# Single clears, a ring of six, and row halves for queries and values in a convolution, attention and expert kernel

## What was changed

- A clear is a copy of one block from DRAM to DRAM: block `NO_BLOCK` is written once from `filler` and waited for, and every other block is copied from it. The 13 clears of a pair become 13 steps, spread over SP's list; the 28 first ones go with them in turn 0, two or three to a step.
- The ring has 6 slots. Loads run 3 blocks ahead (`LEAD`) and wait for the store of the block three back. `EARLY` goes from 7 to 6. `queue_b` on DVE waits for the weights of one block later.
- `h_sb` has one buffer: gelu waits for the outputs of the block before, in the tail half by half.
- `qv` is computed per image: for each of 4 chunks of 112 tokens two matmuls of 64 rows, one on each row half of PE, against 128 columns, into one bank for each image. PE does both in the first of the two steps, when both banks are free. ACT and DVE empty a bank each time, 4 x 64 columns in place of 2 x 128.
- `qs` has one more wait, for DVE's own operation before.
- All slots are new, `SPAN` too. Slots that the text speaks of are in the diff.

```diff
-RING = 4
+RING = 6
+LEAD = 3
-EARLY, QUEUED = 7, 2
+EARLY, QUEUED = 6, 2
...
-SPAN = 688.6
+SPAN = 366.1
...
-    ("clear", ((),), 0, dict(sp=(67, 1.07))),
-    ("tx", GROUPS_OF_ROWS, 0, dict(pe=(36.9, 8.85), act=(32.1, 9.13))),
-    ("raw_free", ((0, 0), (0, 1), (1, 0), (1, 1)), 0, dict(sp=(96.1, 35.39))),
+    ("clear", tuple((k,) for k in range(OPENED)), 0, dict(sp=(5.9, 28.69))),
+    ("tx", GROUPS_OF_ROWS, 0, dict(pe=(2.8, 6.46), act=(6.4, 7.1))),
+    ("raw_free", ((0, 0), (0, 1), (1, 0), (1, 1)), 0, dict(sp=(33, 20.11))),
...
-    ("tok", ((),), 1, dict(sp=(-86.6, 3.41))),
-    ("yt", BATCHES, 1, dict(pe=(-27.6, 11.23), dve=(-2.5, 7.52))),
+    ("tok", ((),), 1, dict(sp=(-14.4, 4.08))),
+    ("yt", BATCHES, 1, dict(pe=(-2.6, 5.32), dve=(8.2, 4.78))),
...
-    ("k", BATCHES, 1, dict(pe=(195.5, 13.03), dve=(203.1, 11.31))),
-    ("qv", HALVES, 1, dict(pe=(198.2, 6.22), act=(200.3, 5.88), dve=(203.8, 5.97))),
+    ("k", BATCHES, 1, dict(pe=(99, 5.43), dve=(92.8, 6.24))),
+    ("qv", HALVES, 1, dict(pe=(103.5, 3.28), act=(112.5, 3.05), dve=(95.8, 4.38))),
...
-    ("route_c", ((),), 1, dict(dve=(698.8, 0.32))),
+    ("route_c", ((),), 1, dict(dve=(350.8, 1.05))),
...
-    ("sc", tuple((j,) for j in range(J)), 1, dict(pool=(817.9, 5))),
+    ("sc", tuple((j,) for j in range(J)), 1, dict(pool=(394.8, 2.88))),
...
-BLOCK_STEPS = (("b_h0", dict(pe=0, act=0.08)), ("b_ev", dict(act=0.08)), ("b_h1", dict(pe=0.39, act=0.41)),
-               ("b_xt", dict(pe=0.25, act=0.32)), ("b_y0", dict(pe=0.45)), ("b_yt", dict(pe=0.52, dve=0.57)),
-               ("b_ld", dict(sp=0.54)), ("b_y1", dict(pe=0.66)), ("b_sc", dict(pool=0.77)))
+BLOCK_STEPS = (("b_h0", dict(pe=0, act=0.18)), ("b_ev", dict(act=0.35)), ("b_h1", dict(pe=0.44, act=0.76)),
+               ("b_xt", dict(pe=0.18, act=0.56)), ("b_y0", dict(pe=0.52)), ("b_yt", dict(pe=0.63, dve=0.74)),
+               ("b_ld", dict(sp=0.07)), ("b_y1", dict(pe=0.92)), ("b_sc", dict(pool=0.97)))
...
-BLOCK_AT = (0, 72.2, 153.9, 213.5, 267.4, 301.6, 388.6, 413.3, 448.8, 522.3, 538, 653.6, 688.6)
+BLOCK_AT = (0, 32.7, 75.7, 106.6, 142.4, 153.3, 192.4, 208.2, 232.7, 268.3, 286.9, 341.9, 366.1)
...
-        h_sb = sb("h_sb", [128, 2, 2, 2, BLK])
+        h_sb = sb("h_sb", [128, 2, 2, BLK])
...
-                        clear(0, CLASSES)
-                        clear(NO_BLOCK, 1)
-                    clear(n * OPENED + CLASSES, OPENED)
+                        sp.dma_start(block_rows(NO_BLOCK, 1), filler[:, :].unsqueeze(1).to_broadcast([128, BT, RW])) \
+                            .then_inc(S["first_cleared"], 16)
+                        sp.wait_ge(S["first_cleared"], 16)
+                    if isinstance(n, int) and n == 0:
+                        for c in range(a[0], CLASSES, OPENED):
+                            clear(c, "first_cleared")
+                    clear(n * OPENED + CLASSES + a[0], "cleared")
...
-            def clear(first, blocks):
...
-                sp.dma_start(dst.rearrange("(k p) w -> p k w", p=128),
-                             filler[:, :].unsqueeze(1).to_broadcast([128, blocks * BT, RW])).then_inc(S["cleared"], 16)
+                return dst.rearrange("(p t) w -> p t w", t=BT)
+            def clear(k, cleared):
+                sp.dma_start(block_rows(k, 1), block_rows(NO_BLOCK, 1)).then_inc(S[cleared], 16)
...
-                if not (isinstance(q4, int) and q4 == 0 and i < 2):
-                    sp.wait_ge(*ring_done("o_stored", block_at(q4, i - 2), 2, 16 * BT))
+                if not (isinstance(q4, int) and q4 == 0 and i < RING - LEAD):
+                    sp.wait_ge(*ring_done("o_stored", block_at(q4, i + LEAD - RING), 2, 16 * BT))
...
-                load_block(*block_at(q4, i + 2))
+                load_block(*block_at(q4, i + LEAD))
...
-                    part = bank_of(n, name, b, half)[0:LC, :].rearrange("p (c w m) -> p c w m", c=2, w=2)
-                    c0 = CH * b + 2 * half
-                    act.copy(VT[0:LC, c0:c0 + 2, :], part[:, :, 1, :]).then_inc(S["v_act"], 1)
+                    part = bank_of(n, name, b, i)[0:LC, :].rearrange("p (c w m) -> p c w m", c=CH, w=2)
+                    act.copy(VT[0:LC, CH * b:CH * b + CH, 64 * i:64 * i + 64], part[:, :, 1, :]).then_inc(S["v_act"], 1)
...
-                        act.wait_ge(*blocks_done("y_full", block_at(q4, i - 2), 1, 1))
+                        act.wait_ge(*blocks_done("y_full", block_at(q4, i - 1), 1, 1))
...
-                    if k >= 2:
-                        act.wait_ge(*tail_done("t_y_full", k - 2))
+                if k >= 1:
+                    act.wait_ge(S["t_y_half"], 2 * (k - 1) + q + 1)
...
-                    t = conv_y[:, BL * b:BL * b + BL]
-                    for c in range(2):
-                        o = LC * (2 * half + c)
-                        ins = pe.matmul(dst[0:LC, 256 * c:256 * c + 256], t[:, o:o + LC],
-                                        WT4[:, 0:2, :].rearrange("p w m -> p (w m)"), start=True, stop=True)
+                    pe.wait_ge(*empty(n, name, b, 1))
                     pe.wait_ge(*at("normed_dve", n, b + 1))
+                    pe.sem_inc(S["halves"], 1)
+                    for c in range(CH):
+                        o = BL * b + LC * c
+                        for i in range(2):
+                            h = slice(64 * i, 64 * i + 64)
+                            ins = pe.matmul(bank_of(n, name, b, i)[0:LC, 128 * c:128 * c + 128].rearrange(
+                                "p (w m) -> p w m", w=2), conv_y[h, o:o + LC], WT4[h, 0:2, h], start=True, stop=True)
...
-                        dve.wait_ge(*ring_done("w_in", block_at(turn_block(n + 2), QUEUED + 1), RING, 64))
+                        dve.wait_ge(*ring_done("w_in", block_at(turn_block(n + 2), QUEUED + LEAD - 1), RING, 64))
...
-                    dve.tensor_tensor(QT[0:LC, c0:c0 + 2, :], part[:, :, 0, :],
-                                      bq_sb[:, :].unsqueeze(1).to_broadcast([LC, 2, 128]), ALU.add) \
+                    dve.tensor_tensor(QT[0:LC, CH * b:CH * b + CH, h], part[:, :, 0, :],
+                                      bq_sb[:, h].unsqueeze(1).to_broadcast([LC, CH, 64]), ALU.add) \
...
+                    dve.wait_ge(*at("qs_dve", n, 2 * b))
```

More of the change, by code:

```diff
@@ L91 @@
-    ("cv", BATCHES, 0, dict(pe=(281.6, 44.75), act=(286.1, 45.1))),
-    ("tok", ((),), 1, dict(sp=(-86.6, 3.41))),
-    ("yt", BATCHES, 1, dict(pe=(-27.6, 11.23), dve=(-2.5, 7.52))),
-    ("ln_m", tuple((0, b) for b in range(NB)), 1, dict(dve=(6.2, 9.32))),
-    ("ln_x", tuple((0, b) for b in range(NB)), 1, dict(dve=(125.6, 5.25))),
-    ("ln_sq", tuple((0, b) for b in range(NB)), 1, dict(act=(100.4, 7.91))),
-    ("ln_v", tuple((0, b) for b in range(NB)), 1, dict(dve=(132.5, 5.02))),
-    ("ln_r", ((0,),), 1, dict(dve=(171.4, 3.5))),
@@ new lines @@
+    ("stats", tuple((i, k) for i in range(2) for k in range(4)), 0, dict(dve=(47.9, 8.52))),
+    ("gs", ((),), 0, dict(pe=(116.4, 1.49), act=(214.7, 8.91), dve=(111.3, 2.97))),
+    ("gs_end", ((),), 0, dict(dve=(112.5, 0.75))),
+    ("norm", tuple((r,) for r in range(4)), 0, dict(act=(130.8, 3.12))),
+    ("cv", BATCHES, 0, dict(pe=(152.3, 23.91), act=(158.1, 23.4))),
+    ("tok", ((),), 1, dict(sp=(-14.4, 4.08))),
+    ("yt", BATCHES, 1, dict(pe=(-2.6, 5.32), dve=(8.2, 4.78))),
+    ("ln_m", tuple((0, b) for b in range(NB)), 1, dict(dve=(15.7, 4.1))),
@@ new lines @@
+    ("ln_x", tuple((0, b) for b in range(NB)), 1, dict(dve=(39.4, 2.38))),
+    ("ln_sq", tuple((0, b) for b in range(NB)), 1, dict(act=(54.9, 4.25))),
+    ("ln_v", tuple((0, b) for b in range(NB)), 1, dict(dve=(46.9, 3.53))),
+    ("ln_r", ((0,),), 1, dict(dve=(73.8, 8.51))),
+    ("ln_c", tuple((0, b) for b in range(NB)), 1, dict(dve=(78.7, 6.45))),
+    ("k", BATCHES, 1, dict(pe=(99, 5.43), dve=(92.8, 6.24))),
+    ("qv", HALVES, 1, dict(pe=(103.5, 3.28), act=(112.5, 3.05), dve=(95.8, 4.38))),
@@ new lines @@
+    ("out", BATCHES, 1, dict(pe=(189.8, 4.95), dve=(187.1, 5.02))),
+    ("ln_m", tuple((1, b) for b in range(NB)), 1, dict(dve=(189.3, 5.52))),
+    ("ln_x", tuple((1, b) for b in range(NB)), 1, dict(dve=(189.5, 5.66))),
+    ("ln_sq", tuple((1, b) for b in range(NB)), 1, dict(act=(204.3, 3.81))),
+    ("ln_v", tuple((1, b) for b in range(NB)), 1, dict(dve=(199.8, 4.74))),
+    ("ln_r", ((1,),), 1, dict(dve=(230, 1.33))),
+    ("ln_c", tuple((1, b) for b in range(NB)), 1, dict(dve=(230.6, 5.03))),
@@ L444, in pre @@
                 if name == "clear":
-                    if isinstance(n, int) and n == 0:
+                    if isinstance(n, int) and n == 0 and a[0] == 0:
                         sp.wait_ge(S["consts_dve"], 1)
@@ L507, in begin @@
                 all_scattered(sp, FIRST_TURN - 2)
-                load_block(0, 0)
-                load_block(0, 1)
+                for i in range(LEAD):
+                    load_block(0, i)
             def blk(name, q4, i, n, slot):
```

124 lines of the change are left out of this document (60 added, 64 removed).

## The computation

```python
x = x + relu(conv3x3(group_norm(x), binary_kernel))
t = x.reshape(32, 3136, 64)                       # tokens
z = layer_norm(t).reshape(32, 64, 3136)
keys, queries, values = Wk @ z + bk, Wq @ z + bq, Wv @ z + bv
K = softmax(keys, over positions);  Q = softmax(queries, within each head)
t = t + (Wr @ (context(K, values) applied to Q) + br).reshape(32, 3136, 64)
z = layer_norm(t)
logits = z @ Wg + bg                              # 8 experts, the best two
t = t + sum over the two of w_e * (gelu(z @ W1[e] + b1[e]) @ W2[e] + b2[e])
```

## The kernel as it stood

| | us |
|---|---|
| Median of 3 runs | 3804.73 (3804.58 to 3805.43) |
| The profiled execution, its own time | 3809.89 |
| Its span, first to last instruction | 3807.8 |
| Mean granted clock of TensorE | 0.89 of 2.4 GHz |

### Profiler output for the unedited kernel

How to read it: one execution, slowest core, us unless ns; L and a number is a source line. 1 busy time by engine, 2 the same in 40 slices (tenths; PEclk the granted TensorE clock), 3 DMA queues, 4 the chain that set the end, 5 groups by cost and what they waited for, 6 DMA issues and landing times.

```text
span 3807.8 us, 59995 instructions
## 1 busy us (share of the span) xinstructions
PE 3028.3 (80%) x16878; PEld 1579.6 (41%) x16878; DVE 2245.5 (59%) x5060; ACT 1918.8 (50%) x3210; POOL 1883.8 (49%) x1837
## 2 busy tenths in 40 slices
PE   1786777879797978969696978879697988559997
PEld 1454545544443444434343444434344444113332
DVE  2468778676756657666756657665757575412222
ACT  0333242365454636555454636554554645338885
POOL 0004153254554627365554627364454656656777
PEclk6888787899898989989898989989898998779998
DMA  9222332331515242242515142342514222224442
GB/s 224 59 55 62 88 84 69 84 85 48 147 53 141 60 116 77 83 119 64 125 51 141 60 123 72 99 102 67 122 56 126 60 77 61 75 69 129 131 109 63
DMA packets 520370, 346.00 MB, mean 91 GB/s; under 512 B 254685, under 2 KB 464356, under 8 KB 517984
## 3 DMA queue, kind: packets, MB, share of 16 engines
q1 hardware_dynamic: 457184, 260.61, 28.1%
q0 software_dynamic: 53760, 78.84, 6.2%
q10 hardware_dynamic: 9088, 2.47, 0.3%
HBM read 197.86 MB, written 147.47 MB: 91 GB/s over the span
## 4 chain that ended last, share of the span: by engine, by line
PE 43%; DVE 18%; issue 11%; ACT 9%; POOL 7%; DMA 6%; SPq 5%; DVEq 0%; POOLq 0%; ACTq 0%
PE psum L874 10%; PE psum L962 5%; POOL out L630 5%; PE psum L971 4%; PE psum L939 3%; DMA raw<-in_x 3%; SPq L481 3%; PE psum L897 3%; PE psum L916 3%; ACT xpad L707 3%; PE psum L932 2%; PE psum L1013 2%; POOL rows L624 2%; PE psum L1022 2%; DVE lnv L1148 2%
## 5 line engine op out<-in xcount | busy, mean ns | idle before, releaser
L630 POOL DMA_INDIRECT out<-o_sb,xb x624 | 679.9, 1090 | 955.4 <-DVE o_sb L1461 747.3
L624 POOL DMA_INDIRECT rows<-R,place_at x784 | 790.6, 1008 | 526.0 <-issue 507.5
L874 PE MATMUL psum<-xpad,conv_w 128*64 128x448 f32 x2688 | 546.1, 557 | 24.7 <-DVE R L1438 17.2
L778 ACT ACTIVATE h_sb<-psum,w2b 128x512 f32<-128x512 f32 x624 | 394.2, 684 | 238.7 <-PE psum L962 236.2
L962 PE MATMUL psum<-xts,w1b 64*128 64x512 f32 x1248 | 399.3, 720 | 92.4 <-ACT h_sb L778 63.9
L971 PE MATMUL psum<-h_sb,w2b 128*64 128x512 f32 x1248 | 370.8, 675 | 71.0 <-ACT h_sb L778 71.0
L861 PE MATMUL psum<-ident,raw 112*128 112x112 f32 x896 | 141.5, 314 | 275.6 <-DMA raw<-in_x 242.5
L1455 DVE TENSOR_TENSOR y_w<-psum,xb 128x512 f32<-128x512 f32 x156 | 107.0, 686 | 384.3 <-PE psum L988 383.6
L874 PEld LDWEIGHTS psum<-xpad,conv_w 128*64 128x64 f32 x2688 | 189.0, 140 | 340.8 <-issue 318.4
L630 POOL DMA_INDIRECT out<-o_sb,xpad x272 | 274.2, 1008 | 111.0 <-issue 87.8
L732 ACT COPY xpad<-psum 128x448 f32<-128x448 f32 x224 | 137.3, 642 | 346.1 <-PE psum L861 344.9
(11 more groups left out here) (231 smaller groups left out, 5644.4 us busy)
## 6 DMA issues: line engine op xcount, KB each, us to landing
rows<-filler SPq DMA_DIRECT2D x16, 3432.0 KB, 16.6
xb<-rows SPq DMA_DIRECT2D x156, 264.0 KB, 2.7
x_tok<-in_x SPq DMA_DIRECT2D x16, 1568.0 KB
w2b<-w2x SPq DMA_DIRECT2D x312, 65.0 KB
w1b<-w1x SPq DMA_DIRECT2D x312, 64.2 KB
xpad<-rows SPq DMA_DIRECT2D x68, 264.0 KB, 2.7
raw<-in_x SPq DMA_DIRECT2D x32, 448.0 KB
raw<-in_x SPq DMA_DIRECT2D x32, 440.0 KB
```

The costliest lines, as they stand in the source:

```text
L624: pool.indirect_dma_start(rows[:, :], bass.IndirectOffsetOnAxis(ap=place_at[:, j:j + 1], axis=0), R[:, j, :], None) \
L630: pool.indirect_dma_start(out_rows, bass.IndirectOffsetOnAxis(ap=block_rows[:, t, COL_ID:COL_ID + 1].bitcast(U32), axis=0), tokens[:, t, : ...
L778: act.activation(h_sb[:, i % 2, e, q, :], psum[:, HB0 + e, :], ACT.Gelu, bias=w2b[:, i, e, 2 * C + q:2 * C + q + 1]).then_inc(S["h_ready"], 1)
L874: ins = pe.matmul(dst[64 * i:64 * i + 64, 0:BL], conv_w[:, t, :], xpad[:, i, r0:r0 + ROWS, dx:dx + HW], start=(t == 0), stop=(t == 5))
```

## Forecast, written ahead of the run

In full turns PE waits for `raw` behind the clearing, with DVE the next limit. Terms -36 - 16 - 264 - 10 - 20 + 5 = -341 us from 3809.9 profiled give 3469, as median 3464; range 3330 to 3650.

## Timing with the edit

The kernel now needs 7.0% less time.

The changed kernel took 3532.72 us, the median of 4 runs (3526.15 to 3554.29), the kernel before 3804.65 us beside it: a ratio of 0.930 with a 95% interval of 0.927 to 0.934, so 272 us or 7% faster. The forecast was 3464 us with a range of 3330 to 3650.

A forecast was written before the change was run, and what follows sets the result against it.

The forecast's parts named there:

- The start, the last turn and the tail: First wait for `raw` shorter, -36 us; last turn bounded by POOL, -20; tail with one hidden buffer, +5 for 68 blocks.
- Turns 1 to 4: Turns without blocks, DVE-bound ahead of the attention, keep that work: -4 us each, -16 in all (0 to -40).
- A copy takes 2.7 us: Each of a turn's 13 DRAM-to-DRAM clears takes 2.7 us, like the block load; bounds 1.3 and 16.6 us.
- The wait of 16 us should all but go: PE's wait for `raw` ahead of the second image's transposes nearly vanishes, and the half clock behind it.
- -24 a turn: In each of 11 full turns the first 106 us become 82; bounds -12 and -40 us.
- What is late next is DVE: Ahead of 1903 us, DVE's 78.3 us lose the 6.4 of `route_c`, moved to the turn before; 72 are left.
- I take the overlap, and still 0: Query and value matmuls on row halves overlap, saving PE 6.5 us a turn, but no time, since DVE binds there.
- Ring of six ... inside the -24: SP's 108.6 us of store waits no longer push back the token load; no gain beyond the -24 us a turn.
- Turn 16: The turn before the last loses `route_c`'s 6.4 us of DVE and some waits: -10 us (0 to -30).
- A: Rival, chance 0.20: only the clearing's 12 us return in each of 11 turns, DVE waits elsewhere; 3642 us.
- B: Rival, chance 0.07: PE alone bounds the turn, 165 us long, -47 a turn; about 3206 us.
- C: Rival, chance 0.07: slow DRAM-to-DRAM copies hold three later loads of `raw`, 44 us a turn; about 3964 us.

The follow-up runs named there:

- the yardstick: The changed kernel run again with no edit, beside its variants on one chip: 3547.21 us, 0.9305 of the kernel before.
- fastest kernel: The changed kernel with the old query and value matmuls, and the routing steps and token load moved earlier: 3488.81 us, 0.9179.
- the key copies' run: ScalarE's copies of the transposed keys moved from slot 161.4 to 157.8 in the fastest kernel: 3533.46 us, 0.9297.

## Looking back

### Why the prediction was right or wrong

**The start, the last turn and the tail** came as worked out: -36.7, -16.9 and +5.6 us. The start is shown to be the clears' form: both runs with the clears in one go give back 34 us there. The tail's 0.1 us a block is shown to be the single hidden buffer. That the last turn's gain is the ring's is shown by the two pairs of runs with four and six slots (174 to 154 us in the new order, 171 to 158 in the old).

**Turns 1 to 4** came out at -15.7 against -16, but the number is luck. With the old `qv` this stretch takes 451.8 us, 23 less than before, and the row halves, which the forecast had at 0, give back 8 to 11 (459.5 in the changed kernel, 462.6 in the yardstick).

**"A copy takes 2.7 us"** was mis-sized: 6.1 us on the median in the changed kernel. Nothing hangs on it there, since the copies stand apart.

**"The wait of 16 us should all but go"**: right. PE's wait for `raw` is 0.1 us a full turn in the yardstick.

**"-24 a turn"** is the term that failed, at -17.6 (-19.3 in the yardstick's nine turns; the two ahead of them gained only some 14 each). Four of the runs lead from the old kernel to the changed one, a part at a time. The nine turns of each, cut at the first matmul of the keys and at the end of the last one of the queries and values (means in us):

| | scan to first keys | to the last of `qv` | to the next scan | turn |
|---|---|---|---|---|
| before | 83.1 | 28.5 | 100.9 | 212.5 |
| with spread clears | 72.4 | 28.5 | 100.3 | 201.2 |
| and the ring of six | 70.3 | 28.8 | 100.7 | 199.8 |
| and the new order | 59.8 | 28.4 | 103.3 | 191.5 |
| and the row halves: the yardstick | 59.5 | 33.1 | 100.6 | 193.2 |

By the ratios these steps are worth 137, 26 and 129 us, and the last one costs 27. With the old `qv` the stretch up to the last of `qv`, which the forecast had at -24, did lose 23.4 us, but not by the steps that it was worked out from, so that this agreement is in part luck; 2.4 us came back behind it, where the forecast had no change. The row halves add 4.6 us ahead of the last of `qv` and take 2.7 off behind it. Three steps were wrong:

- *"What is late next is DVE", with `route_c` moved to the end of the turn before.* `route_c` stayed in the head of the turn. Where the routing steps were moved ahead, the token load was late next, and with that mended too the turn gained 2.4 us. So work taken from DVE ahead of the token addition was worth little; in that fastest kernel PE is busy for 171.9 of 189.1 us.
- *"I take the overlap, and still 0" for the row halves.* The overlap is there: 154 us against 234 for the same columns. The matmuls' share was worth some 38 us, and the wait for two of four banks cost 65, so the part lost 27 us. The prediction named that wait and dismissed it, because DVE was taken to be what all waited for. PE does wait for DVE's emptying there, but the wait for two banks at once leaves DVE less to empty meanwhile: from the first keys to the last of `qv` DVE is busy for 82% of the time in the yardstick and for 94% with the old matmuls. The Trainium skill ("TensorEngine Tiling (Array Packing)", PSUM Bottleneck) says that tiling does not speed up the emptying of PSUM; the runs agree (ScalarE's copies of the values keep it busy for 80.0 us before and 80.8 after), and go further, since the way that the halves take the banks made PE wait for the emptying.
- *"Ring of six ... inside the -24"*, as a side matter of the token load. In the new order it is a condition for half of the gain. By the ratios to the kernel before, all with the old `qv`:

| | ring of four | ring of six |
|---|---|---|
| old order, spread clears | 0.9639 | 0.9571 |
| new order, spread clears | 0.9612 | 0.9233 |
| new order, old clears | 0.9889 | not run (0.9520 with the row halves) |

With four slots the new order is worth 10 us over the spread clears, which the intervals of the two runs do not tell from nothing, and with six 129. That the old order's idle time hid the late loads of blocks, and the shorter turn has nowhere to hide them, is the reading that fits PE's waits for `xb` (67.8 us against 238.2 with four slots).

**Turn 16**, forecast at -10 for `route_c` and some waits, brought +1.2. That `route_c` stayed in the head does not explain it: with the routing steps and the token load moved ahead the stretch takes 180.7 us, against 182.6 without, and in the old order with spread clears and the ring of six 174.2. So clears and ring bring 8 us there and the new order takes them back; what in it does so stays open.

**The rivals.** A (only the clearing's 12 us a turn) is close to the run of the clears alone: 3661 us against 3642. B did not come, but PE's share of the turn rose from 82% to 88%. C did not come: copies of 6.1 us cost the later loads nothing that PE waited for. The row halves overlap. Of the signs to watch, the raw waits (34.5 us) and the tail (5.42 us) came; DVE at over 90% did not (87% and 77%), turns of 188 us did not, and L897's work fell by 36%, not over 40% (239.7 to 154.1 us). Of the signs of being wrong one came, DVE waiting for stores; it came in the last turn, which the forecast took to be bound by POOL:

```profile
DVE o_sb L1480 <- DMA out<-o_sb,xb: 68.3, 5, 20.0
```

### What to carry to other kernels

A wait that goes is worth what the next wait leaves of it; ask for the next one on every queue that the faster turn will press, the loads' and stores' too. Parts of a change can be worth little singly and much together: here the order was worth 10 us with a ring of four and 129 with a ring of six. A term that comes out right can be two errors that cancel: look at it with each part of the change taken out. A faster matmul that must hold two buffers at once can lose to a slower one that holds one.

### What the hardware showed that was not expected

- An issue on SP's queue can itself take long: the one of `raw` took 11.17 us right behind the clear of 3432 KB, 4.17 us where the clear had left 7.5 us earlier, and 0.32 us with no clear ahead. SP issues nothing else meanwhile.
- Both PE and DVE stand still for about 3 us once a turn with nothing that the profile names, at the first instructions of their lists. Waits of the kernel before, and of the changed kernel with the routing steps earlier:

```profile
PE psum L962 <- issue: 28.5, 9, 3.8
```

```profile
PE psum L981 <- issue: 21.7, 10, 3.3
```

  Nine turns run in a loop and the others are written out, and the wait comes nine or ten times in every kernel run here (19 to 40 us in sum), at the step that PE's list begins with. In the changed kernel I took it for a wait for `route_c`, but with the steps moved it is still there (21.7 us, 27.7 in the yardstick). That it is the loop's return is inferred from place and count; it was not tried.
- Turns of one kernel differ by the granted clock. Two turns of the fastest kernel:

```profile
2006.27:2198.38 192.11, 176.17 (x1002) 96.66 (x1001) 135.10 (x306) 108.50 (x186) 109.48 (x105) 0.92 0.37 103
2198.38:2386.25 187.87, 170.22 (x1012) 91.28 (x1014) 135.23 (x306) 111.32 (x188) 108.31 (x105) 0.97 0.38 105
```

PE has 15.9 us of idle time in the slower and 17.7 in the faster one. The difference is 6 us of busy time at 0.92 against 0.97. So PE's idle time alone does not tell which order is better, as the key copies' run also shows; what in an order lowers the clock stays open.
